# A Mamba block and a mixture of experts on eight cores: the first stage of TensorE reordered, and B of the last two chunks broadcast from memory

## The chip, the cores and the metric

The kernel runs on all 8 cores of one Trainium2 chip. Each core computes one batch of 512 tokens with 128 features; the weights are the same on every core and nothing is exchanged. The metric is device time in microseconds of the slowest core. The engines are TensorE (PE; PEld are its weight loads), VectorE (DVE), ScalarE (ACT), GpSimd (POOL) and SyncE (SP, which here only issues DMAs).

## The reference

```python
x  = x + LN(attn(LN(x)))            # LN without gain, over 128 features
x  = x + LN(ffn(LN(x)))
# attn: xn = LN(x)*g + b;  xi, z = split(xn @ W_in)          (256 channels each)
#   xc = silu(causal_conv4(xi) + conv_b)
#   dt_lo, Bm, Cm = split(xc @ W_xp, [8, 24])                (8, 16 and 16 columns)
#   delta = softplus(dt_lo @ W_dt + dt_bias);  A = -exp(A_log)
#   h_t = h_{t-1} * exp(delta_t A) + (delta_t xc_t) B_t      (256 channels x 16 states)
#   y_t = h_t . C_t + xc_t * D_skip;   out = (y * silu(z)) @ W_out + input
# ffn: softmax over the 2 best of 8 router logits, then
#   sum_e w_e * (relu(x @ W1[e] + b1[e]) @ W2[e] + b2[e])    (128 -> 512 -> 128)
```

## The kernel before

Channels lie on the partitions in two halves of 128 (`NH` = 2), time lies along the free dimension. The 512 tokens are four chunks `c` of 128, the 16 states are eight pairs `p` (`NP` = 8). One pair of one chunk goes through five engines:

- ScalarE computes the decays `exp(delta A)` into `aring` (line 633).
- TensorE spreads two rows of B over 128 partitions, with a matmul of a selector `pick` against the rows in `xd`, into the PSUM bank `vb[i % 3]` (`spread_b`, line 840), two pairs ahead.
- VectorE multiplies that by `du` = delta * xc in place (`drive`, line 1080), adds the state carried over from the chunk before (line 1103), and scans (line 1094) into `hst` in SBUF.
- GpSimd multiplies `hst` by C, which is broadcast from a small buffer in memory into `cb` (`product_of`, line 531), and for some pairs adds the two states (line 536); both results go to `pring`.
- TensorE transposes and sums `pring` into `ypsum` (`sum_states`, line 864), to which `skip` adds xc * D_skip as a product with diagonal matrices `diag` (line 852).

After a chunk's eighth pair VectorE gates the sum (`gate`, line 1109). Then come the output projection, two normalizations, the router and the eight experts of that chunk, woven into the pairs of the next two chunks: `layer1` (line 927) and `layer2` (line 943) on TensorE, `relu` (line 681) on ScalarE, `add_expert` (line 1153) on VectorE.

Every engine runs a program in a fixed order, written out by loops over (chunk, pair, quarter), 32 steps a chunk. Tables say at which step of which chunk something else is put in: `PREPARE` for the work on the tokens of chunks 1 to 3 (convolution `half_conv`, gate `gate_in`, `x_dbl`, step sizes `time_steps`), which runs during chunk 0; `BEHIND`, `LAYER1`, `HIDDEN`, `LAYER2`, `EXPERT` for the output and the experts. `KEEP` puts idle products (line 747 and 751, 128x512, each two instructions) at given steps. Engines meet only at semaphores: an engine that waits holds back all that stands behind it in its own order. SyncE issues its DMAs in order as well and waits before some of them.

The stage ahead of chunk 0 (head) has chunk 0's own transpose, convolution and `x_dbl(0)`, then `first_step`: the product of `W_dt` (8 rows) with the 8 rows of `xdc` (line 814), which gives chunk 0's delta.

## Time and profile before

| | |
|---|---|
| three runs | 134.81, 135.01, 135.51 us |
| profiled execution | 134.70 us, of which 132.7 us are the span of its slowest core, core 6 |
| spans of the eight cores | 129.7 to 132.7 us |
| busy on core 6 | PE 87%, ACT 74%, DVE 69%, POOL 57% |
| granted TensorE clock | 0.997 to 1.000 on all cores |

The span runs from a core's first to its last instruction; the 2.0 us that the execution takes beyond it lie around it. Times in the rows are microseconds from the start of each core's own span. A matmul of f32 is recorded as two instructions, one of the spread as a single one; a transpose is one. `x8` behind a row of the timeline counts instructions merged into it.

### The profile page before, as it was taken

Reading aid. Unit: us, or ns where it says so; the run is one execution under the profiler, and the core shown is the slowest. Engines: PE = TensorE matmul, PEld = TensorE weight load, DVE = VectorE, ACT = ScalarE, POOL = GpSimd, SP = SyncE. Lnnn points to the kernel's source line nnn. Section 1 sums busy time; section 2 is a strip of 40 time slices with the busy share of each in tenths; the row PEclk is TensorE's granted clock in tenths of the full one; section 3 lists DMA queues with packets and bytes.
Section 4 is the critical chain, followed back from the end, with each engine's and each line's share of the span. In section 5 each row is a group of like instructions: output and inputs, shape, how many; then the busy total and the mean of one; then the engine's idle time right before and its main releaser. Section 6 shows DMA issues by size and latency. Waiting matters only on the chain.

```text
span 132.7 us, 2645 instructions; the slowest of 8 cores (129.7 to 132.7 us)
## 1 busy us (share of the span) xinstructions
PE 115.3 (87%) x817; PEld 100.3 (76%) x817; DVE 91.3 (69%) x238; ACT 98.5 (74%) x337; POOL 76.0 (57%) x124
## 2 busy tenths in 40 slices
PE   0517989999896989999999999899999899999980
PEld 0306747575565579999989899899999789999970
DVE  2294578276878869998789999969989524242252
ACT  3367799957897489997869999838999427709831
POOL 4027706976295967999708999972898600530000
PEclk9999999999999999999999999999999999999999
DMA  2650288400498979104500000000000000000001
GB/s 70 114 159 0 58 231 213 179 0 10 82 249 238 328 246 382 64 5 123 193 5 2 2 0 20 0 0 5 0 0 5 20 0 2 0 7 0 0 0 40
DMA packets 6397, 10.12 MB, mean 76 GB/s; under 512 B 1528, under 2 KB 3184, under 8 KB 6384
## 3 DMA queue, kind: packets, MB, share of 16 engines
q1 hardware_dynamic: 5964, 9.83, 25.2%
q10 hardware_dynamic: 420, 0.14, 0.4%
q8 instruction: 6, 0.10, 0.3%
q14 instruction: 7, 0.06, 0.2%
HBM read 9.67 MB, written 0.29 MB: 75 GB/s over the span
## 4 chain that ended last, share of the span: by engine, by line
PE 62%; DVE 14%; issue 8%; ACT 6%; POOL 4%; DMA 4%; SPq 1%; DVEq 0%; POOLq 0%
PE opsum L943 15%; PE hpsum L927 13%; PE ypsum L864 7%; DMA xs<-in_L_attn_x 4%; PE work L747 3%; PE hpsum L778 3%; PE vb L840 3%; PE ypsum L943 3%; PE vb L927 3%; DVE vb L1080 2%; DVE hst L1094 2%; PE work L806 2%; DVE stc L1013 2%; PE work L889 1%; PE opsum L795 1%
## 5 line engine op out<-in xcount | busy, mean ns | idle before, releaser
L531 POOL TENSOR_TENSOR pring<-hst,cb 128x512 f32<-128x512 f32 x32 | 40.8, 1276 | 10.3 <-DMA cb<-c_dram 6.7
L633 ACT ACTIVATE aring<-delta,Amat 128x127 f32<-128x127 f32 x128 | 41.0, 396 | 0.0
L1094 DVE TENSOR_TENSOR_SCAN hst<-aring,vb 128x512 f32<-128x512 f32 x32 | 38.8, 1213 | 1.1 <-ACT aring L633 1.1
L681 ACT ACTIVATE hb<-hpsum,b_cols 128x128 f32<-128x128 f32 x112 | 31.6, 380 | 1.4 <-PE hpsum L927 1.0
L927 PE MATMUL hpsum<-xft,w 128*128 128x128 f32 x224 | 30.3, 280 | 0.0
L943 PE MATMUL opsum<-w,hb 128*128 128x128 f32 x224 | 30.1, 278 | 0.1
L943 PEld LDWEIGHTS opsum<-w,hb 128*128 128x128 f32 x224 | 27.2, 192 | 0.4 <-issue 0.2
L927 PEld LDWEIGHTS hpsum<-xft,w 128*128 128x128 f32 x224 | 27.1, 192 | 0.4
L1080 DVE TENSOR_TENSOR vb<-du,vb 128x512 f32<-128x512 f32 x32 | 21.9, 688 | 4.2 <-PE vb L840 3.7
L1153 DVE SCALAR_TENSOR_TENSOR acc<-opsum,wr,acc 128x128 f32<-128x128 f32 x28 | 9.7, 345 | 10.7 <-PE opsum L943 6.8
L864 PE MATMUL ypsum<-ident,pring 128*128 128x128 f32 x100 | 15.8, 276 | 0.0
L840 PE MATMUL vb<-xd,pick 88*128 88x128 f32 x64 | 14.5, 318 | 1.0 <-DVE hst L1094 1.0
L864 PEld LDWEIGHTS ypsum<-ident,pring 128*128 128x128 f32 x100 | 11.6, 141 | 2.6 <-issue 1.4
L840 PEld LDWEIGHTS vb<-xd,pick 88*128 88x128 f32 x64 | 10.6, 212 | 3.1 <-DVE hst L1094 2.4
L536 POOL TENSOR_TENSOR pring<-pring 128x256 f32<-128x256 f32 x14 | 10.2, 729 | 1.1
L495 POOL TENSOR_SCALAR ex<-lg,mx 128x8 f32<-128x8 f32 x4 | 1.4, 348 | 16.4 <-DVE mx L1132 16.4
L778 PE MATMUL hpsum<-xnT,wconv 128*128 128x384 f32 x16 | 7.7, 622 | 0.0
L573 ACT ACTIVATE rsc<-mvc 128x1 f32<-128x1 f32 x8 | 1.6, 205 | 7.0 <-DVE mvc L1018 7.0
L778 PEld LDWEIGHTS hpsum<-xnT,wconv 128*128 128x128 f32 x16 | 3.7, 252 | 1.8 <-issue 0.9
L465 POOL TENSOR_TENSOR wconv<-win,conv_raw 128x128 f32<-128x128 f32 x8 | 3.8, 514 | 1.7 <-DVE xn L1031 1.7
L681 ACT ACTIVATE hb<-vb,b_cols 128x128 f32<-128x128 f32 x16 | 4.4, 374 | 0.5 <-PE opsum L943 0.5
L747 PE MATMUL work<-idle 128*128 128x512 f32 x10 | 4.7, 602 | 0.0
(139 smaller groups left out, 147.9 us busy)
## 6 DMA issues: line engine op xcount, KB each, us to landing
cb<-c_dram SPq DMA_DIRECT2D x8, 512.0 KB, 6.2
w<-in_L_ffn_W SPq DMA_DIRECT2D x2, 1024.0 KB, 9.9
conv_raw<-in_L_attn_conv_w SPq DMA_DIRECT2D x1, 512.0 KB, 5.0
out_x<-xo SPq DMA_DIRECT2D x4, 64.0 KB, 1.5
xs<-in_L_attn_x SPq DMA_DIRECT2D x1, 192.0 KB, 4.8
win<-in_L_attn_W_in ACTq DMA_DIRECT2D x1, 128.0 KB, 2.7
wz<-in_L_attn_W_in SPq DMA_DIRECT2D x1, 128.0 KB, 4.9
wout<-in_L_attn_W_out SPq DMA_DIRECT2D x1, 128.0 KB
```

The lines of the kernel that those rows point to most:

```text
L531: pool.tensor_tensor(pring[:, i % RP, :, :, :], hst[:, 2 * p:2 * p + 2, :, :], cb[:, c % CBUF, 2 * p:2 * p + 2, :].unsqueeze(2).broadcast_ ...
L536: pool.tensor_tensor(pring[:, i % RP, 0, :, :], pring[:, i % RP, 0, :, :], pring[:, i % RP, 1, :, :], ALU.add).then_inc(p_ready, 1)
L633: act.activation(aring[:, i % RA, s, h, 1:P], delta[:, h, c * P + 1:(c + 1) * P], ACT.Exp, scale=Amat[:, h, n:n + 1]).then_inc(exp_done, 1)
L681: last = act.activation(hb[:, i % HID, f, :], hidden_bank(c, e)[:, f * P:(f + 1) * P], ACT.Relu, bias=b1_cols[:, u:u + 1])
L778: last = pe.matmul(hpsum[h][:, 0:REST], wconv[:, k, h * P:(h + 1) * P], xnT[:, k + P:k + T], start=(k == 0), stop=(k == TAPS - 1))
L840: last = pe.matmul(vb[i % VB][:, s, NH - 1, :], pick[:, n:n + 1].broadcast_to([XR, P]), xd[:, span(c)], start=True, stop=True)
L864: last = pe.matmul(ypsum[:, h * P:(h + 1) * P], pring[:, i % RP, s, h, :], ident[:, :], is_transpose=True, start=False, stop=(p == NP - 1 ...
L927: last = pe.matmul(hidden_bank(c, e)[:, f * P:(f + 1) * P], w1[:, e, f * P:(f + 1) * P], xft[:, c, :], start=True, stop=True)
L943: last = pe.matmul(bank[:, 0:D], hb[:, (E * c + e) % HID, f, :], w2[:, e, f, :], start=(f == 0), stop=(f == FC - 1))
L1080: dve.tensor_tensor(v, du[:, :, span(c)].unsqueeze(1).broadcast_to([P, 2, NH, P]), v[:, :, NH - 1, :].unsqueeze(2).broadcast_to([P, 2, NH, ...
L1094: dve.tensor_tensor_scan(hst[:, 2 * p:2 * p + 2, :, :].rearrange("p s h t -> p (s h t)"), aring[:, i % RA, :, :, :].rearrange("p s h t -> ...
L1153: dve.scalar_tensor_tensor(out=acc[:, c, :], in0=expert_bank(c, e)[:, 0:D], scalar=wr[:, c, e:e + 1], in1=acc[:, c, :], op0=ALU.mult, op1= ...
```

## The change

Five things, of which the diff shows the core.

1. `W_dt` stands in a tile of 48 rows whose other 40 are zero, and is multiplied with all 48 rows of `xdc`. (The router weights and b2 are widened to 128 rows in the same way.) VectorE zeroes the three tiles at its very start, and two DMAs wait for that.
2. One idle product of 128x128 (`fill(0)`) stands between `x_dbl(0)` and `first_step`.
3. `gate_in(0)` goes to step 3, ahead of the spread of pair 3, and the idle products that `KEEP` lists for steps 5, 6 and 7, which the condition `p > 1` left out, are now issued.
4. `skip` transposes `xcd` = xc * D_skip, which GpSimd computes: chunk 0 ahead of the pairs, where it used to make `diag`, and chunks 1 to 3 at step 27 of chunk 0. `skip(0)` moves from step 5 to step 11.
5. Chunks 2 and 3 have no `spread_b`. SyncE stores their B rows to memory and loads them broadcast into `bb` in SBUF (four DMAs of 512 KB). `drive` reads `bb` there. `xd` is kept for two chunks.

```diff
- 'pe_gate0': 4,
+ 'pe_gate0': 3,
+ 'pool_skip': 27}
...
-            sp.dma_start(wdt[:, :], W_dt).then_inc(wdt_loaded, 16)
+            sp.wait_ge(step_zeroed, 1)
+            sp.dma_start(wdt[DT_ROW:DT_ROW + RANK, :], W_dt).then_inc(wdt_loaded, 16)
...
+            def load_b(c):
+                if c == FROM_MEMORY:
+                    sp.wait_ge(b_stored, 16)
+                for part in range(PARTS):
+                    ns = slice(part * NST // PARTS, (part + 1) * NST // PARTS)
+                    sp.dma_start(bb[:, c - FROM_MEMORY, ns, :].rearrange("p n t -> p (n t)"),
+                                 b_dram[c - FROM_MEMORY, ns].rearrange("n t -> (n t)").partition_broadcast(P)
+                                 ).then_inc(b_loaded[c - FROM_MEMORY][part], 16)
...
             load_c(1)
+            store_b()
             load_w1(1)
             load_w2(0)
+            load_b(2)
             load_c(2)
             load_w2(1)
+            load_b(3)
             load_c(3)
...
+            def skip_input(g):
+                if g == 0:
+                    pool.wait_ge(late_copied, 1)
+                pool.wait_ge(xc_ready, NH * (g + 1))
                 for h in range(NH):
-                    last = pool.tensor_scalar(diag[:, h, :], ident[:, :], late_cols[:, DSC + h:DSC + h + 1], None, ALU.mult)
-                last.then_inc(diag_made, 1)
+                    last = pool.tensor_scalar(xcd[:, h, group(g)], xc[:, h, group(g)], late_cols[:, DSC + h:DSC + h + 1], None,
+                                              ALU.mult)
+                last.then_inc(skip_scaled, 1)
...
                 for h in range(NH):
-                    pe.matmul(ypsum[:, h * P:(h + 1) * P], xc[:, h, span(c)], diag[:, h, :], start=(h == 0), stop=False,
-                              skip_group_check=True)
+                    pe.matmul(ypsum[:, h * P:(h + 1) * P], xcd[:, h, span(c)], ident[:, :], is_transpose=True, start=(h == 0),
+                              stop=False, skip_group_check=True)
...
             x_dbl(0)
+            fill(0)
             first_step()
+            fill(1)
...
-                            if VB <= ahead < NP * NCH:
+                            if VB <= ahead < NP * FROM_MEMORY:
                                 spread_b(ahead // NP, ahead % NP)
                         others(c, 4 * p + q)
-                        if q == 1 and p == 1 and c == 0:
-                            pe.wait_ge(idle_zeroed, 1)
+                        if q == 3 and p == 2 and c == 0:
                             skip(c)
...
-                        if c > 0 or p > 1:
+                        if c > 0 or p > 0:
                             keep_busy(STEPS * c + 4 * p + q)
...
-                dve.wait_ge(b_filled, i + 1)
                 v = vb[i % VB][:, :, :, :]
+                if c < FROM_MEMORY:
+                    dve.wait_ge(b_filled, i + 1)
+                    b = v[:, :, NH - 1, :]
+                else:
+                    if p % (NP // PARTS) == 0:
+                        dve.wait_ge(b_loaded[c - FROM_MEMORY][p // (NP // PARTS)], 16)
+                    dve.wait_ge(scan_done, i - VB + 1)
+                    b = bb[:, c - FROM_MEMORY, 2 * p:2 * p + 2, :]
                 dve.tensor_tensor(v, du[:, :, span(c)].unsqueeze(1).broadcast_to([P, 2, NH, P]),
-                                  v[:, :, NH - 1, :].unsqueeze(2).broadcast_to([P, 2, NH, P]), ALU.mult).then_inc(drive_done, 1)
+                                  b.unsqueeze(2).broadcast_to([P, 2, NH, P]), ALU.mult).then_inc(drive_done, 1)
```

TensorE's order in the head, before, from `x_dbl(0)` (L806) to the last part of the convolution (L778); L840 is the spread, L795 the gate, L852 the skip, L747 idle products, L864 the sums:

```order
L806 MATMUL work<-xc,wxp 88x128 x2
L814 MATMUL opsum<-xdc,wdt 128x128 x2
L840 MATMUL vb<-xd,pick 128x128 x6
L778 MATMUL hpsum<-xnT,wconv 128x384 x2
L840 MATMUL vb<-xd,pick 128x128 x2
L795 MATMUL opsum<-wz,xnT 128x256 x2
L852 MATMUL ypsum<-diag,xc 128x128 x2
L840 MATMUL vb<-xd,pick 128x128 x2
L778 MATMUL hpsum<-xnT,wconv 128x384 x4
L747 MATMUL work<-idle 128x512 x2
L864 MATMUL ypsum<-ident,pring 128x128 x2
L840 MATMUL vb<-xd,pick 128x128 x2
```

The same place in the changed kernel, where the lines are L845, L853, L879, L812, L829, L892, L781 and L904:

```order
L845 MATMUL work<-xc,wxp 88x128 x2
L835 MATMUL hpsum<-idle 128x128
L853 MATMUL opsum<-xdc,wdt 128x128 x2
L879 MATMUL vb<-xd,pick 128x128 x6
L812 MATMUL hpsum<-xnT,wconv 128x384 x2
L829 MATMUL opsum<-wz,xnT 128x256 x2
L879 MATMUL vb<-xd,pick 128x128 x2
L781 MATMUL work<-idle 128x512 x3
L879 MATMUL vb<-xd,pick 128x128 x2
L812 MATMUL hpsum<-xnT,wconv 128x384 x4
L781 MATMUL work<-idle 128x512 x2
L892 MATMUL ypsum<-ident,xcd 128x128 x2
```

The gate has moved ahead of the spread of pair 3, and three idle products stand where gate and skip stood, ahead of the spread of pair 4.

GpSimd's order at the end of chunk 0 in the changed kernel (du for chunk 1, then products L561 and carried states L520):

```order
L513 TENSOR_TENSOR du<-delta,xc 128x2x128
L507 TENSOR_SCALAR xcd<-xc,late_cols 128x384
L507 TENSOR_SCALAR xcd<-xc,late_cols 128x384
L520 TENSOR_TENSOR carried<-a_first,hst 128x24
L561 TENSOR_TENSOR pring<-hst,cb 128x512
L520 TENSOR_TENSOR carried<-a_first,hst 128x8
L561 TENSOR_TENSOR pring<-hst,cb 128x512
```

The two L507 are new; the carried states for chunk 1 and the products of pairs 6 and 7 now stand behind them.

VectorE in chunk 2 of the changed kernel, from a drive to the next but one:

```order
L1132 TENSOR_TENSOR vb<-du,bb 128x512
L1146 SCALAR_TENSOR_TENSOR hst<-aring,vb 128x512
L1155 TENSOR_TENSOR vb<-vb,carried 128x4
L1205 SCALAR_TENSOR_TENSOR acc<-opsum,wr,acc 128x128
L1132 TENSOR_TENSOR vb<-du,bb 128x512
```

Nothing has moved here; the drive's second operand has gone from `vb` in PSUM to `bb` in SBUF, so that it has two operands in SBUF.

## Rows read from the trace of the kernel before

**Rows 1.** The page: shares of the chain that ended last.
```profile
PE 62%; DVE 14%; issue 8%; ACT 6%; POOL 4%; DMA 4%; SPq 1%; DVEq 0%; POOLq 0%
```

**Rows 2.** Spans and granted clocks of the cores.
```profile
core 5: 129.7 us, clock 1.000
core 6: 132.7 us, clock 0.998
```

**Rows 3.** Timeline, TensorE, core 6: start us, duration us, instruction, count, idle before.
```profile
12.68 1.19 PE L814 MATMUL opsum<-xdc,wdt 8*128 8x128 f32 x4 [0.42 <-issue]
...
18.53 0.69 PE L840 MATMUL vb<-xd,pick 88*128 88x128 f32 x2 [0.52 <-DVE hst L1094]
19.01 2.01 PE L795 MATMUL opsum<-wz,xnT 128*128 128x256 f32 x4
...
22.00 3.29 PE L778 MATMUL hpsum<-xnT,wconv 128*128 128x384 f32 x8
```

**Rows 4.** Timeline, TensorE, core 5, the same place.
```profile
17.85 1.08 PE L795 MATMUL opsum<-wz,xnT 128*128 128x256 f32 x4
...
19.56 2.79 PE L778 MATMUL hpsum<-xnT,wconv 128*128 128x384 f32 x8
22.19 1.88 PE L747 MATMUL work<-idle 128*128 128x512 f32 x4
```

**Rows 5.** Timeline, ScalarE, core 6.
```profile
31.38 0.48 ACT L606 ACTIVATE xdc<-work 48x384 f32<-48x384 f32 x1 [0.69 <-PE work L806]
```

**Rows 6.** Timeline, ScalarE, core 5.
```profile
28.73 0.48 ACT L606 ACTIVATE xdc<-work 48x384 f32<-48x384 f32 x1 [0.69 <-PE work L806]
```

**Rows 7.** Timeline, GpSimd, core 6, end of chunk 0.
```profile
34.64 0.72 POOL L483 TENSOR_TENSOR du<-delta,xc 128x256 f32<-128x256 f32 x1 [1.45 <-ACT delta L620]
36.45 0.27 POOL L490 TENSOR_TENSOR carried<-a_first,hst 128x24 f32<-128x24 f32 x1 [1.10 <-ACT a_first L640]
```

**Rows 8.** Groups by line and shape: busy us, mean ns, idle before.
```profile
L531 POOL TENSOR_TENSOR pring<-hst,cb 128x512 f32<-128x512 f32 x32 | 40.8, 1276 | 10.3 <-DMA cb<-c_dram 6.7 <-DVE hst L1094 1.9 <-PE ypsum L864 1.4
...
L478 POOL TENSOR_SCALAR diag<-ident,late_cols 128x128 f32<-128x128 f32 x2 | 1.4, 691 | 0.0
```

**Rows 9.** Timeline, core 1, around 14.1 us.
```profile
13.98 0.57 POOL L465 TENSOR_TENSOR wconv<-win,conv_raw 128x128 f32<-128x128 f32 x1
...
14.10 0.61 DVE L1068 TENSOR_TENSOR du<-delta,xc 128x128 f32<-128x128 f32 x1
```

**Rows 10.** The two instructions of L1068 on core 6: ns min/median/max.
```profile
L1068 DVE TENSOR_TENSOR du<-delta,xc x2: 293/307/321, 14.3 to 14.6; 128x128 f32<-128x128 f32 x2
```

**Rows 11.** Busy us (count) by engine in two stretches, core 6, granted clock.
```profile
core 6: us, PE busy (x) PEld busy (x) DVE busy (x) ACT busy (x) POOL busy (x), PEclk, DMA share, GB/s
73.00:84.40 11.40, 11.30 (x98) 10.90 (x97) 10.74 (x22) 10.94 (x42) 10.69 (x15) 1.00 0.02 6
57.00:105.80 48.80, 47.43 (x407) 45.71 (x405) 42.96 (x110) 41.17 (x157) 38.00 (x54) 1.00 0.08 26
```

**Rows 12.** Timeline, VectorE and GpSimd, core 6, end of chunk 2.
```profile
79.74 0.34 DVE L1169 SCALAR_TENSOR_TENSOR xo<-acc,rso,x 128x128 f32<-128x128 f32 x1
...
79.85 1.37 POOL L531 TENSOR_TENSOR pring<-hst,cb 128x512 f32<-128x512 f32 x1
...
80.27 0.69 DVE L1080 TENSOR_TENSOR vb<-du,vb 128x512 f32<-128x512 f32 x1
...
82.39 1.28 POOL L531 TENSOR_TENSOR pring<-hst,cb 128x512 f32<-128x512 f32 x1
...
84.42 0.42 DVE L1109 TENSOR_TENSOR ygt<-ypsum,gz 128x256 f32<-128x256 f32 x1 [0.26 <-PE ypsum L864]
```

**Rows 13.** Timeline, TensorE, core 6, chunk 2.
```profile
76.30 0.42 PE L840 MATMUL vb<-xd,pick 88*128 88x128 f32 x2
76.56 1.10 PE L943 MATMUL opsum<-w,hb 128*128 128x128 f32 x8
```

**Rows 14.** DMA issues: count, KB each, median us to landing.
```profile
cb<-c_dram SPq DMA_DIRECT2D x8, 512.0 KB, 6.2
```

More of the change, by code:

```diff
@@ L16 @@
 EXP_LN_TABLES, SILU_TABLES, SOFTPLUS_TABLES = "natural_log_exp_and_others", "silu_and_others", "softplus"
+FILL = [1, 0]
 KEEP = {5: 1,
@@ L63 @@
  'pe_dt': 21,
- 'act_soft': 10}
+ 'act_soft': 10,
+ 'pool_skip': 27}
 LEAD = {0: 7, 1: 3, 2: 2, 3: 1}
@@ L213, in mamba_moe_kernel @@
     FIRST, LAST = 0, NCH - 1
+    FROM_MEMORY, PARTS = 2, 2
     ctx = ExitStack()
@@ L259, in mamba_moe_kernel @@
         xc = sb("xc", [P, NH, T])
+        xcd = sb("xcd", [P, NH, T])
         gz = sb("gz", [P, NCH, DI])
-        xd = sb("xd", [XR, T], F32R)
+        xd = sb("xd", [XR, FROM_MEMORY * P], F32R)
         xdc = sb("xdc", [C_ROW + NST, T])
@@ L268, in mamba_moe_kernel @@
         cb = sb("cb", [P, CBUF, NST, P])
+        bb = sb("bb", [P, NCH - FROM_MEMORY, NST, P])
         aring = sb("aring", [P, RA, 2, NH, P])
@@ L328, in mamba_moe_kernel @@
         dt_filled, delta_ready, du_ready = sem("dt_filled"), sem("delta_ready"), sem("du_ready")
-        c_stored = sem("c_stored")
+        c_stored, b_stored = sem("c_stored"), sem("b_stored")
+        b_loaded = [[sem(f"b_loaded{c}{part}") for part in range(PARTS)] for c in range(FROM_MEMORY, NCH)]
         c_loaded = [sem(f"c_loaded{k}") for k in range(CBUF)]
@@ L401, in load_w2, with store_b @@
                 sp.dma_start(w2[:, es, :, :], W2[es].rearrange("e (f p) n -> p e f n", p=P)).then_inc(w2_loaded[k], 16)
+            def store_b():
+                sp.dma_start(b_dram.rearrange("c n t -> n c t"),
+                             xdc[RANK:RANK + NST, FROM_MEMORY * P:T].rearrange("n (c t) -> n c t", t=P)).then_inc(b_stored, 16)
+            def load_b(c):
[6 more added lines that the diff above has]
+                                 ).then_inc(b_loaded[c - FROM_MEMORY][part], 16)
             def store_c(g):
@@ L422, in _ @@
             sp.dma_start(brb[:, :], b_router.partition_broadcast(P)).then_inc(ffn_loaded, 16)
-            sp.dma_start(b2s[:, :], b2).then_inc(ffn_loaded, 16)
+            sp.wait_ge(bias_zeroed, 1)
+            sp.dma_start(b2s[0:E, :], b2).then_inc(ffn_loaded, 16)
             load_w1(0)
@@ L542, in others @@
                         step_input(k)
+                if c == 0 and s == PREPARE["pool_skip"]:
+                    skip_input(1)
                 for k, at in ((c - 2, s + STEPS), (c - 1, s)):
@@ L548, in others @@
                                 stage_of(k)
-            skip_weights()
+            skip_input(0)
             for c in range(NCH):
@@ L667, in turn_weights @@
                 act.wait_ge(wrT_filled, c + 1)
-                act.activation(wrT[:, span(c)], work[0:E, 0:P], ACT.Copy).then_inc(wrT_ready, 1)
+                if c == 0:
+                    act.wait_ge(route_zeroed, 1)
+                act.activation(wrT[0:E, span(c)], work[0:E, 0:P], ACT.Copy).then_inc(wrT_ready, 1)
             def begin_sum(c):
@@ L796, in gate_in, with fill @@
                 last.then_inc(z_filled, 1)
+            def fill(k):
+                pe.wait_ge(idle_zeroed, 1)
+                for _ in range(FILL[k]):
+                    pe.matmul(hpsum[0][:, 0:P], idle[:, 0:P], idle[:, 0:P], start=True, stop=True)
             def x_dbl(g):
@@ L813, in first_step @@
                 for h in range(NH):
-                    last = pe.matmul(opsum[:, h * P:(h + 1) * P], wdt[:, h * P:(h + 1) * P], xdc[DT_ROW:DT_ROW + RANK, span(0)],
+                    last = pe.matmul(opsum[:, h * P:(h + 1) * P], wdt[:, h * P:(h + 1) * P], xdc[:, span(0)],
                                      start=True, stop=True)
@@ L825, in time_steps @@
                     last = pe.matmul((hpsum[1] if h == 0 else opsum)[:, 0:REST], wdt[:, h * P:(h + 1) * P],
-                                     xdc[DT_ROW:DT_ROW + RANK, P:T], start=True, stop=True)
+                                     xdc[:, P:T], start=True, stop=True)
                 last.then_inc(dt_filled, 1)
@@ L844, in skip @@
             def skip(c):
+                if c < 2:
+                    pe.wait_ge(skip_scaled, c + 1)
                 if c == 0:
-                    pe.wait_ge(diag_made, 1)
                     pe.wait_ge(xnT_ready, 2)
@@ L1052, in split_xdbl @@
             def split_xdbl(g):
-                n = P if g == 0 else REST
+                n = P if g == 0 else (FROM_MEMORY - 1) * P
+                to = span(0) if g == 0 else slice(P, FROM_MEMORY * P)
                 dve.wait_ge(xd_filled, g + 1)
@@ L1058, in split_xdbl @@
                     dve.wait_ge(xdc_ready, g + 1)
-                dve.tensor_copy(xd[:, group(g)], work[0:XR, 0:n]).then_inc(xd_high, 1)
+                dve.tensor_copy(xd[:, to], work[0:XR, 0:n]).then_inc(xd_high, 1)
                 dve.wait_ge(xd_high, g + 1)
-                dve.tensor_tensor(xd[LOW_ROW:XR, group(g)], work[LOW_ROW:XR, 0:n],
-                                  xd[LOW_ROW:XR, group(g)].bitcast(F32), ALU.subtract).then_inc(xd_ready, 1)
+                dve.tensor_tensor(xd[LOW_ROW:XR, to], work[LOW_ROW:XR, 0:n], xd[LOW_ROW:XR, to].bitcast(F32), ALU.subtract
+                                  ).then_inc(xd_ready, 1)
             def first_step_input():
```

17 lines of the change are left out of this document (10 added, 7 removed).

## The prediction

> **What bounds the kernel now.** I read the chain that ended last first: TensorE has 62% of it, VectorE 14% [rows 1]. An average over stages says little, so next the busy times of two stretches. From 57.0 to 105.8 us, where chunks 1 to 3 are scanned, TensorE is busy 47.43 of 48.80 us, VectorE 42.96 and GpSimd 38.00; from 73.0 to 84.4, with the second half of chunk 2, they are busy 11.30, 10.74 and 10.69 of 11.40 [rows 11]. The reader is to see that here three engines are full at once: VectorE has 0.66 us to spare in 11.40, and whatever gives TensorE room soon meets VectorE.
>
> Then the cores beside each other, since the metric is the slowest. Core 5 spans 129.7 us, core 6 132.7 [rows 2]. The timelines of TensorE tell why. The four instructions of the gate product took 2.01 us on core 6 and 1.08 on core 5 [rows 3, 4], the 1.2 and the 2.4 GHz level, though the granted clock is close to 1 on both [rows 2]: the granted clock does not show this level, the duration of equal instructions does. On core 5 TensorE was at the upper level from the gate on, at 17.85 us; on core 6 the second convolution still needed 3.29 us for eight instructions where core 5 needed 2.79. Before this, core 6 had a wait of 0.42 ahead of the W_dt product at 12.68 and one of 0.52 at 18.53 [rows 3]. ScalarE copies `xdc` of the later chunks at 28.73 on core 5 and at 31.38 on core 6 [rows 5, 6]: 2.65 us, nearly the whole difference of the spans. So the head is bound by TensorE on the slow core.
>
> **The head, edit by edit.** The 48 rows do not change the number of columns that TensorE streams, and the zeroing runs on VectorE before the first tokens arrive: nothing. The idle product goes into the wait of 0.42 [rows 3]. I take the head's order to raise TensorE's level by 18.5 us on every core, as on core 5. The gate product now goes ahead of the spread of pair 3, which cannot start before 18.53 (it waits for the scan). From there on at the upper level: spread 0.3, three idle products at two instructions of 0.43 each = 2.6 (four took 1.88; the eight before them took 2.79 but the next began 2.63 after them, so a group ends with a tail of 0.16, and 1.72 / 4 = 0.43 [rows 4]), spread 0.3, so the second convolution starts at 21.7 in place of 22.00 [rows 3]. It takes 2.63 on core 5 (19.56 to 22.19 [rows 4]) against 3.1: 0.5 gained. The two transposes of the skip cost 0.2 here. The gain at the copy of `xdc` is 0.3 + 0.5 - 0.2 = 0.6 us on core 6: the idle products eat most of what the clock gives, and cores like 5 lose their lead, which the metric does not see.
>
> The new `skip_input(1)` on GpSimd goes the other way. It stands behind `du` (ends 35.36) and ahead of the carried states (36.45, after 1.10 us of waiting [rows 7]). No row has a scaling of 384 columns; the bounds for one are 0.69, which 128 columns took, and 1.28, the two-operand product of 512 [rows 8]. I take 1.1, nearer the longer for its length, so 2.2 for two. Half is covered by the wait of 1.10; the other 1.1 moves carried states, the products of pairs 6 and 7, and with them the first gate. Net: +1.1 - 0.6 = **+0.5 us** at chunk 0's gate. Bounds: -0.6 where it is hidden, and 2.6 - 1.1 - 0.6 = +0.9. The smaller split of `xd` on VectorE saves about half a microsecond that waits for GpSimd's du anyway: nothing.
>
> **The spreads of chunks 2 and 3.** Sixteen pairs of instructions leave TensorE. One holds it 0.26 us (76.30 to the next at 76.56 [rows 13]): 4.1 us of its time. But they lie where VectorE is full: it spares 0.66 us in 11.40 and 5.84 in all 48.80 [rows 11], and most of the latter is in the waits for the router's chain, which has no spread in it. I count **-0.7**, bounds 0 and -2.
>
> **The drives with two operands in SBUF.** This is the cost that the rest does not show. Before, a drive reads `du` in SBUF and B in PSUM. Which rows have two operands of VectorE in SBUF, beside a running GpSimd instruction that reads SBUF too? `du` of chunk 0 on core 1: started at 14.10 while GpSimd's product ran from 13.98 to 14.55, it took 0.61 us [rows 9]; on core 6 the same instruction took 0.29 to 0.32 [rows 10]. So it stood still for 0.30 of the 0.45 us that GpSimd had left: the last 0.15 of a GpSimd instruction do not hold it. And in turn: `xo` reads `acc` and `x1` from SBUF at 79.74, and GpSimd's product of 79.85 took 1.37 in place of 1.28 [rows 8, 12]. They exclude each other.
>
> By the Trainium skill ("SBUF — State Buffer", Who interferes with whom) a VectorE instruction with two SBUF inputs and a GpSimd one that reads SBUF take turns, and the second one blocks until the first has ended. The trace agrees on the turns, not on the last 0.15 us. With that rule alone each wait would be the whole rest of the GpSimd instruction, 0.64 on average, and the sum over sixteen below 16 x 0.78 x 0.64 = 8.0 us.
>
> Sixteen drives become such instructions. GpSimd is busy 38.00 of 48.80 us, 78% [rows 11], mostly in products of 1.28 [rows 8]. A drive that meets one at random waits half of it less 0.15: 0.49. 16 x 0.78 x 0.49 = 6.1 us. The stretch at the end of chunk 2 can be followed singly, with exclusion as in rows 9. The two drives before the rows shown just slip in behind GpSimd, but each keeps it from reading for over 0.5 (all but 0.15 of a drive's 0.69), so I have GpSimd 0.8 late at 79.74. There `xo` meets the late addition: +0.45. The drive of 80.27 then meets the product of pair 6, whose start stood at 79.85 [rows 12]: about +1.0. The last product, at 82.39, waits for the scan behind it and for the drive between: +1.7, and so the gate at 84.42 [rows 12]. 1.7 for five drives would be 5.4 for sixteen. Some of it falls into waits that VectorE has today (5.84 us in the stretch), so I take **+4.7 us**, under both. Bounds: 6.1 less two thirds of 5.84 = 2.2 below; 8.0 above, if nothing falls there.
>
> A late drive makes late the scan behind it on VectorE, GpSimd's product, the sum and the gate. Behind the gate stand the projection, the router and the experts of that chunk; the tail after chunk 3's gate has no slack of its own, so the delay arrives at the end. `load_b` adds four transfers of 512 KB; they land in about 6.2 us like those of `cb` [rows 14] and are issued long before 57: covered.
>
> **The sum**, against the profiled execution: 134.7 + 0.5 - 0.7 + 4.7 = 139.2 us. It lay 0.3 under the median of the runs shown, 135.01, so the prediction for the median is **139.5 us**. Its own range: 134.7 - 0.6 - 2.0 + 2.2 = 134.3 to 134.7 + 0.9 + 8.0 = 143.6, where not all ends meet: 136 to 142.
>
> **The rivals.** (a) VectorE and GpSimd do not hinder each other in the drives. Against it rows 9; for it that a drive writes to PSUM, which `du` does not, and that one such row is thin. Then 4.7 falls away and TensorE's gain reaches its bound: 135.0 + 0.5 - 2.0 = 133.5, or 133 if the skip hides too. This ends on the other side; it decides from the point where a drive beside a running GpSimd product keeps its 0.69 us [rows 12]. (b) The turns exist but fall into idle time of VectorE and are paid by TensorE's freed time: 135.0 within 0.5. Against it that VectorE is 94% busy where five of them lie. (c) B's transfers push the second half of `W2` back, by at most one landing of 6.2 us [rows 14]; part of it would be seen at `layer2` of expert 4, some 2 us on top: 141.5. For it: the load of chunk 2's B stands on SyncE's queue ahead of it. Against: SyncE issues all of them long before expert 4 of chunk 0 is due. (d) TensorE, now waiting for VectorE, falls back to 1.2 GHz in chunks 2 and 3. For it: on core 6 the level stayed low across waits of only 0.42 and 0.52 [rows 3]. Against it: that was a start from the lower level, and TensorE is 97% busy in this stretch today [rows 11]. If it fell for 5 us of work: +2.5, 142.
>
> **Chances.** The forecast 66%, (a) 15%, (b) 9%, (c) 6%, (d) 4%. What a measurement of this kernel can tell from no change is 0.5%, 0.7 us. Faster: (a) and a part of (b), 18%. Same: 6%. Slower: 76%. For 8 in 10 the range takes in (c), (d) and, at its lower end, the edge of (a): 133.4 to 142.0 us.
>
> **What would show it.** Right: drives from `bb` whose mean is well over 0.69 us, up to 1.7 for single ones, while those of chunks 0 and 1 keep 0.69; GpSimd's products of chunks 2 and 3 with a mean over 1.35; TensorE with idle time released by VectorE and GpSimd between 57 and 110 us; on all cores the gate product of the head at 1.1 us or at least the second convolution at 2.8; the first gate half a microsecond later on core 6; two scalings of about 1.1 us. Wrong: drives that stay at 0.69 us throughout, which alone would leave (a). I would be wrong in size if GpSimd, held back, comes to stand in step with VectorE so that the drives fall between its products.

## The result, and the profile after

The changed kernel took 142.51 us, the kernel before 134.91 beside it: ratio 1.056, 95% interval 1.048 to 1.064. A second measurement gave 143.56 against 134.96, 1.063 (1.058 to 1.068). So the change costs 7.6 to 8.5 us, where 4.5 were forecast (139.5 against 135.0), and both times lie above the range of the prediction, which ends at 142.0. Any execution can fall into a slower state, in which a group of cores takes some per cent longer, and every time and ratio here is taken over the others (the time is a median, the ratio an average, so the two can differ by some tenths of a per cent). The rows below come from the profiled execution of the second measurement (143.56 us).

The page of the changed kernel, clocks in 40 slices and the chain's shares, which answer to [rows 1]:

```profile
span 141.4 us, 2597 instructions; the slowest of 8 cores (138.0 to 141.4 us)
...
PEclk9999999999985799999999999559999999999998
...
PE 50%; DVE 15%; POOL 13%; issue 8%; ACT 8%; DMA 3%; SPq 1%; POOLq 0%; DVEq 0%
```

GpSimd's share of the chain went from 4 to 13%, TensorE's from 62 to 50, and the slowest core's TensorE clock fell twice. The cores (compare [rows 2], where both clocks are close to 1):

```profile
core 0: 138.3 us, clock 0.985
...
core 4: 141.4 us, clock 0.947
...
core 7: 138.3 us, clock 1.000
```

Core 7, whose clock never fell, is still 5.6 us slower than the slowest core before. Core 4 ends another 3.1 us later, although its first gate came 1.2 us earlier (table of gates below): the falls of its clock cost it 4.3 us. The groups of core 0 answer to [rows 8] and [rows 10]: busy us, mean ns, idle before.

```profile
L561 POOL TENSOR_TENSOR pring<-hst,cb 128x512 f32<-128x512 f32 x32 | 42.3, 1326 | 10.2 <-DMA cb<-c_dram 5.8 <-DVE hst L1146 3.0 <-PE ypsum L904 1.3
L1132 DVE TENSOR_TENSOR vb<-du,bb 128x512 f32<-128x512 f32 x16 | 14.2, 888 | 0.0
L566 POOL TENSOR_TENSOR pring<-pring 128x256 f32<-128x256 f32 x14 | 11.6, 826 | 1.1
L1132 DVE TENSOR_TENSOR vb<-du,vb 128x512 f32<-128x512 f32 x16 | 10.9, 687 | 4.4 <-PE vb L879 3.5 <-POOL du L513 0.8
L507 POOL TENSOR_SCALAR xcd<-xc,late_cols 128x384 f32<-128x384 f32 x2 | 2.5, 1242 | 0.0
```

The drives that read `bb` take 888 ns on average, those that read PSUM 687 as ever; GpSimd's products rose from 1276 to 1326 over all four chunks, so by about twice that in the two chunks concerned. Single instructions at chunk 2's gate, core 0, VectorE and GpSimd, answer to [rows 12]:

```profile
85.09 0.80 DVE L1132 TENSOR_TENSOR vb<-du,bb 128x512 f32<-128x512 f32 x1
...
88.61 0.42 DVE L1161 TENSOR_TENSOR ygt<-ypsum,gz 128x256 f32<-128x256 f32 x1 [1.29 <-PE ypsum L904]
88.95 1.55 DVE L1132 TENSOR_TENSOR vb<-du,bb 128x512 f32<-128x512 f32 x1
```

```profile
84.07 1.26 POOL L561 TENSOR_TENSOR pring<-hst,cb 128x512 f32<-128x512 f32 x1
85.41 1.05 POOL L566 TENSOR_TENSOR pring<-pring 128x256 f32<-128x256 f32 x1
...
88.68 1.27 POOL L561 TENSOR_TENSOR pring<-hst,cb 128x512 f32<-128x512 f32 x1
```

The drive of 88.95 stood still for 1.55 - 0.69 = 0.86 us, while the product had 88.68 + 1.27 - 88.95 = 1.00 left: all but 0.14 of it, close to the 0.15 worked out from [rows 9]. In turn the addition of 85.41, beside a drive that ended at 85.89, took 1.05 in place of 0.73.

Then TensorE at the same gate, on core 4, where everything stands some 2 us later:

```profile
85.63 0.38 PE L904 MATMUL ypsum<-ident,pring 128*128 128x128 f32 x2
87.93 0.44 PE L904 MATMUL ypsum<-ident,pring 128*128 128x128 f32 x2 [1.92 <-POOL pring L566]
...
91.05 0.66 PE L919 MATMUL work<-ident,ygt 128*128 128x128 f32 x2 [0.61 <-DVE ygt L1161]
91.51 1.91 PE L983 MATMUL opsum<-w,hb 128*128 128x128 f32 x8
```

Eight such instructions take 1.06 us on core 0, the level of 2.4 GHz; here, behind breaks of 1.92 and 0.61 us, they take 1.91, the level of 1.2 GHz. Core 0 had the same breaks (1.91 and 0.61) and kept its level. The windows of both cores:

```profile
core 4: us, PE busy (x) PEld busy (x) DVE busy (x) ACT busy (x) POOL busy (x), PEclk, DMA share, GB/s
39.00:49.00 10.00, 8.44 (x26) 4.75 (x25) 5.64 (x17) 3.96 (x15) 7.40 (x9) 0.66 0.94 305
...
88.00:97.00 9.00, 8.39 (x47) 7.76 (x48) 5.00 (x15) 3.07 (x12) 6.32 (x8) 0.62 0.01 2
```

```profile
core 0: us, PE busy (x) PEld busy (x) DVE busy (x) ACT busy (x) POOL busy (x), PEclk, DMA share, GB/s
...
88.00:97.00 9.00, 7.12 (x59) 6.51 (x59) 7.39 (x22) 5.05 (x20) 5.11 (x7) 1.00 0.01 2
57.00:112.00 55.00, 46.10 (x380) 42.43 (x379) 47.90 (x112) 42.30 (x162) 45.02 (x55) 1.00 0.16 49
```

TensorE, 97% busy in [rows 11], is now busy 46.10 of 55, 84%; GpSimd rose from 38.00 to 45.02 us for the same three chunks, and what it stands still in a turn counts as busy.

### The profile page after: what moved, and what is told of

Same layout as the page of the kernel before. It is cut to its first block, busy times and chain, and to the rows that moved or that the text cites. A ratio compares the mean times of both kernels' runs of the same rounds, so it can differ in the third digit from the quotient of the medians.

```text
span 141.2 us, 2597 instructions; the slowest of 8 cores (138.8 to 141.2 us)
## 1 busy us (share of the span) xinstructions
PE 117.9 (83%) x785; PEld 99.2 (70%) x785; DVE 95.0 (67%) x241; ACT 98.1 (70%) x337; POOL 84.2 (60%) x126
## 4 chain that ended last, share of the span: by engine, by line
PE 51%; DVE 15%; POOL 13%; ACT 9%; issue 9%; DMA 2%; POOLq 0%; DVEq 0%; ACTq 0%
PE opsum L983 10%; PE hpsum L967 8%; POOL pring L561 5%; PE hpsum L812 5%; PE ypsum L904 4%; PE hpsum L785 4%; DVE vb L1132 4%; ACT aring L665 3%; PE work L781 3%; DVE hst L1146 3%; PE ypsum L983 3%; PE vb L967 3%; ACT hb L715 2%; PE vb L879 2%; DMA xs<-in_L_attn_x 2%
## 5 line engine op out<-in xcount | busy, mean ns | idle before, releaser
L561 POOL TENSOR_TENSOR pring<-hst,cb 128x512 f32<-128x512 f32 x32 | 42.4, 1329 | 9.6 <-DVE hst L1146 3.6
L983 PE MATMUL opsum<-w,hb 128*128 128x128 f32 x224 | 31.0, 283 | 0.4 <-ACT hb L715 0.2
L904 PE MATMUL ypsum<-ident,pring 128*128 128x128 f32 x100 | 16.7, 283 | 6.1 <-POOL pring L566 3.2
L904 PEld LDWEIGHTS ypsum<-ident,pring 128*128 128x128 f32 x100 | 11.8, 144 | 9.3 <-POOL pring L561 4.4
L1132 DVE TENSOR_TENSOR vb<-du,bb 128x512 f32<-128x512 f32 x16 | 13.8, 861 | 0.0
L1132 DVE TENSOR_TENSOR vb<-du,vb 128x512 f32<-128x512 f32 x16 | 10.9, 687 | 4.0 <-PE vb L879 3.1
L566 POOL TENSOR_TENSOR pring<-pring 128x256 f32<-128x256 f32 x14 | 11.6, 828 | 1.1
L879 PE MATMUL vb<-xd,pick 88*128 88x128 f32 x32 | 7.6, 336 | 0.0
L781 PE MATMUL work<-idle 128*128 128x512 f32 x16 | 7.5, 602 | 0.0
L688 ACT ACTIVATE yg<-work 128x256 f32<-128x256 f32 x4 | 1.5, 384 | 8.1 <-PE work L919 8.1
L812 PE MATMUL hpsum<-xnT,wconv 128*128 128x384 f32 x16 | 7.1, 581 | 0.0
L879 PEld LDWEIGHTS vb<-xd,pick 88*128 88x128 f32 x32 | 5.4, 216 | 1.5 <-issue 1.2
L785 PE MATMUL hpsum<-idle 128*128 128x512 f32 x8 | 6.1, 907 | 0.0
```

Source lines behind the costliest of these rows:

```text
L561: pool.tensor_tensor(pring[:, i % RP, :, :, :], hst[:, 2 * p:2 * p + 2, :, :], cb[:, c % CBUF, 2 * p:2 * p + 2, :].unsqueeze(2).broadcast_ ...
L781: pe.matmul(work[:, :], idle[:, 0:P], idle[:, :], start=True, stop=True)
L785: pe.matmul(hpsum[1][:, :], idle[:, 0:P], idle[:, :], start=True, stop=True)
L812: last = pe.matmul(hpsum[h][:, 0:REST], wconv[:, k, h * P:(h + 1) * P], xnT[:, k + P:k + T], start=(k == 0), stop=(k == TAPS - 1))
L879: last = pe.matmul(vb[i % VB][:, s, NH - 1, :], pick[:, n:n + 1].broadcast_to([XR, P]), xd[:, span(c)], start=True, stop=True)
L904: last = pe.matmul(ypsum[:, h * P:(h + 1) * P], pring[:, i % RP, s, h, :], ident[:, :], is_transpose=True, start=False, stop=(p == NP - 1 ...
```

## The experiments

All ratios are to runs of the kernel before on the same chip. A label such as e5 names a kernel of the experiments, in the order in which they were planned. The starts of the four gates (VectorE, `ygt`) carry most of what follows; they are read from the timelines:

| kernel, core | gates of chunks 0 to 3 (us) | gaps |
|---|---|---|
| before, 6 | 40.11, 61.91, 84.42, 105.83 | 21.8, 22.5, 21.4 |
| edits 1 to 3 (e5), 4 | 40.98, 62.45, 84.78, 105.86 | 21.5, 22.3, 21.1 |
| changed without edit 4 (e6), 0 | 40.02, 62.36, 86.95, 110.39 | 22.3, 24.6, 23.4 |
| changed, spreads kept (e3), 0 | 41.75, 64.09, 88.72, 112.17 | 22.3, 24.6, 23.5 |
| changed, 7 | 41.73, 64.07, 88.65, 112.07 | 22.3, 24.6, 23.4 |
| changed, 4 | 40.49, 65.44, 90.48, 115.16 | 25.0, 25.0, 24.7 |

**Head alone, memory alone.** e1 takes out every part of edit 5; e2 adds edit 5 alone to the kernel before.

```diff
-                            if VB <= ahead < NP * FROM_MEMORY:
+                            if VB <= ahead < NP * NCH:
```

> The first four edits alone, with B of all chunks spread by TensorE and no load of B. The prediction gave these edits +0.5 us (skip scalings +1.1, head -0.6): 135.4 us. Rival: they cost more than was said. In the changed kernel the two scalings took 1.25 us each, the first gate of core 6 came at 41.86 in place of 40.11, and the granted clock of several cores fell already at 41 to 48 us, before any drive read B from memory: then 137 us or more, and the fall of the clock at 41 to 48 us is seen here too.

Measured 136.20 us, 1.012 (1.010 to 1.015): +1.6. The rival holds in its mechanism, the clock fell on six of eight cores between 41 and 49 us; its 137 us was too much.

> The kernel before with the fifth edit alone: B of chunks 2 and 3 from memory, the head as before. The prediction gave it +4.7 - 0.7 = +4.0: 138.9 us. If the whole of the 8.0 us were due to it, 142.9. If the fall of the clock at 88 to 97 us comes from TensorE waiting in these chunks, it is seen here too, on several cores.

Measured 140.26 us, 1.042 (1.038 to 1.045): +5.7. Between 36 and 115 us the clock fell on one core of eight only (core 3), not on several, so most of this is not the clock.

**Spreads kept; loads only.** In e3 TensorE spreads all pairs and the drive waits for that, but reads `bb`. In e4 the transfers stay and the drive reads PSUM.

```diff
-                    dve.wait_ge(scan_done, i - VB + 1)
+                    dve.wait_ge(b_filled, i + 1)
                     b = bb[:, c - FROM_MEMORY, 2 * p:2 * p + 2, :]
```

> The changed kernel with the sixteen spreads of chunks 2 and 3 still made by TensorE, while the drives read B from SBUF. TensorE's work of before and the drives' two SBUF operands together. If VectorE and GpSimd taking turns is the cost, this is as slow as the changed kernel, 142.9 us, or up to 1 us slower, with drives of 0.86 us. If the cost is that TensorE has too little to do and its clock falls in chunk 2 and 3, the spreads give it work, the clock stays at 1.00 after 57 us and the time is 2 us or more lower, 141 us or less.

Measured 141.53 us, 1.052 (1.049 to 1.055). Against e1 that is +5.3 us by the two operands alone. From 57 to 115 us the clock held at 1.00 on all cores. The changed kernel is slower than this by 0.4% in the first measurement, whose interval overlaps, and by 1.0% in the second, whose interval does not: taking the spreads from TensorE gained nothing and lost 0.6 to 1.5 us. Where the clock holds, the gates show that nothing was gained: core 7 of the changed kernel and core 0 of e3 have the same gaps within 0.05 us.

> The changed kernel with B of chunks 2 and 3 stored and loaded as there, and the drives waiting for it, but the drives read B from PSUM where TensorE spreads it, as in the kernel before. If the transfers are hidden, its time is that of the four head edits alone within 0.5 us; if they push the second half of W2 or of C back, it is 1 to 2 us slower than that.

Measured 136.19 us, 1.012 (1.009 to 1.015), the same as e1: the transfers are hidden. The clock fell on seven cores between 41 and 49 us with all spreads in place, so that early fall does not need them gone.

**Without edit 4.** `diag` is made as before and `skip` multiplies with it; e5 without, e6 with B from memory.

```diff
-            skip_input(0)
+            skip_weights()
```

> Edits 1 to 3 without edit 4: the skip goes through diagonal matrices as before, made by GpSimd ahead of the pairs, and no B from memory. Theory: edit 4 is the whole cost of the head. Its two scalings held GpSimd 2.48 us from 34.43 on one core, the sums of pairs 6 and 7 came late, TensorE then had breaks of 0.38, 0.56 and 0.43 us before the gate and its clock fell. Without it the granted clock stays at 1.00 from 36 to 57 us on every core and the time is 134.0 us, 0.6 under the kernel before. Rival: the order of TensorE's head costs it, and it stays at 136.2 us.

Measured 134.39 us, 0.998 (0.994 to 1.001). Against e1, edit 4 costs 1.5%, 2.0 us, and without it the clock stays at 1.00 from 36 to 57 us on all cores.

> The changed kernel without edit 4 (skip through diagonal matrices as before). If each part adds up: 134 + 5.5 = 139.5 to 140 us, with no fall of the clock at 41 to 48 us. If the fall at 88 to 97 us comes from the missing spreads alone, it is still seen here and the time is about 141 us; if it needs the earlier one or the lateness of chunk 0, it is not.

Measured 140.46 us, 1.040 (1.035 to 1.044): 5.7 us above e5, 3.1 us below the changed kernel. The early fall was still there on three cores (2, 4 and 7), and on 2 and 7 the late one too; that it would be absent was wrong.

**One operand in SBUF.**

```diff
-                dve.tensor_tensor(v, du[:, :, span(c)].unsqueeze(1).broadcast_to([P, 2, NH, P]),
-                                  b.unsqueeze(2).broadcast_to([P, 2, NH, P]), ALU.mult).then_inc(drive_done, 1)
+                    dve.tensor_tensor(v, v, b.unsqueeze(2).broadcast_to([P, 2, NH, P]), ALU.mult).then_inc(drive_done, 1)
```

> The changed kernel, but the drives of chunks 2 and 3 multiply B from SBUF with what stands in their own PSUM bank and leave du out, so that they have one operand in SBUF; the same elements are read and written, the transfers stay. If two SBUF operands of VectorE are what makes drives and GpSimd take turns, these drives take 0.69 us again, GpSimd's products 1.28, and the time is 136.5 us, or up to 1 lower with TensorE freed of the spreads. If it is the reading of the freshly broadcast tile, or the write into PSUM beside GpSimd, they stay at 0.86 us and the time at 142 us.

Measured 137.16 us, 1.015 (1.012 to 1.019). Its groups:

```profile
L561 POOL TENSOR_TENSOR pring<-hst,cb 128x512 f32<-128x512 f32 x32 | 40.6, 1270 | 9.9 <-DMA cb<-c_dram 4.8 <-DVE hst L1148 2.6 <-PE ypsum L904 2.2
...
L1132 DVE TENSOR_TENSOR vb<-vb,bb 128x512 f32<-128x512 f32 x16 | 11.1, 694 | 0.0
```

694 and 1270 ns: drives and products no longer hold each other, though the tile, the transfers and the writes to PSUM are those of the changed kernel. Of the 8.5 us 6.4 are gone. This shows the cause of the largest part.

0.4 us are left over e1, with no spreads and no turns in the drives. They are a turn of another instruction. Chunk 3's gap is 22.2 us on all eight cores, 21.1 in e1, and `xo`, which reads `acc` and `x1` from SBUF, explains it; core 0 of e1, then of e7:

```profile
103.99 0.35 DVE L1195 SCALAR_TENSOR_TENSOR xo<-acc,rso,x 128x128 f32<-128x128 f32 x1
```

```profile
104.23 2.52 POOL L561 TENSOR_TENSOR pring<-hst,cb 128x512 f32<-128x512 f32 x2
105.48 1.42 DVE L1223 SCALAR_TENSOR_TENSOR xo<-acc,rso,x 128x128 f32<-128x128 f32 x1
```

In e7 it took 1.42 to 1.44 us on every core, beside GpSimd's products (the row has two, one behind the other). In e5 it met a product on cores 0 and 2 only (1.46), and these two have a last gap of 22.2 us, the other six 21.1. So one turn at the wrong place costs a whole microsecond of the span, in kernels without `bb` too.

**The changed kernel again.**

> The changed kernel itself again, so that the parts are compared on one chip: 142.0 to 142.9 us.

Measured 143.56 us, 1.063 (1.058 to 1.068), 0.7 over the expectation. Seven cores had the fall between 36 and 57 us, four of them (2 to 5) also the one between 85 and 115 us, which cost 0.8 us of the last two gaps on core 5 and 1.7 on core 4; core 7 had none. In the first measurement six cores had that late fall, in e3, with the spreads kept, none.

The traces also tell which cores lose most. On eight of the 32 cores profiled in e1, e4 and the two profiles of the changed kernel the fall was long (a granted clock of 0.66 between 39 and 49 us, 0.83 or 1.00 on the others). They are exactly the eight whose gate product in the head took 1.03 or 1.04 us in place of up to 1.91, those whose TensorE had reached the upper level first. In the changed kernel these cores (core 4 in the second measurement, 1, 4 and 7 in the first) are also the slowest. Why it is so was not tried.

**One chunk from memory.**

```diff
-    FROM_MEMORY, PARTS = 2, 2
+    FROM_MEMORY, PARTS = 3, 2
```

> Edits 1 to 3, and B from memory for chunk 3 alone: eight drives with two operands in SBUF in place of sixteen. In the runs so far two of a chunk's drives lie ahead of the gate of the chunk before it and cost 0.9 us there, the rest cost 2.3 us up to its own gate. So the gate of chunk 2 comes 0.9 later than without, that of chunk 3 another 2 to 2.3: 134.4 + 3 = 137.4 us. If TensorE's missing spreads and its clock were the cost, it would be 135 to 136 us.

Measured 138.01 us, 1.025 (1.019 to 1.031): 3.6 us over e5, somewhat more than half of 5.7. On core 0 the last two gaps are 23.6 and 23.4 us, 1.3 and 2.4 more than on core 4 of e5, where 0.9 and 2 to 2.3 were expected. Five cores also had a fall between 85 and 115 us.

**Where edit 4's cost comes from.** e9 puts each scaling into a wait of GpSimd; e14 does so in the changed kernel.

```diff
- 'pool_skip': 27}
+ 'pool_skip': [20, 23]}
```

> Edits 1 to 4 without B from memory (136.2 us so far), but the two scalings of 384 columns put into two waits that GpSimd has in that kernel: one ahead of the product of pair 5 (a wait of 1.26 us), one ahead of du of chunk 1 (1.45 us), in place of both behind du. If edit 4 costs only by what it makes late, the first gate comes 1.2 us earlier after the copy of xdc (8.7 us after it in place of 10.05), the clock stays at 1.00 at 41 to 48 us and the time is 134.4 us. If GpSimd's added work or the transposes cost by themselves, it stays at 136 us.

Measured 133.45 us, 0.991 (0.988 to 0.994). GpSimd on core 4 of e1, then of e9:

```profile
33.73 0.73 POOL L493 TENSOR_TENSOR du<-delta,xc 128x256 f32<-128x256 f32 x1 [1.45 <-ACT delta L632]
34.43 2.48 POOL L487 TENSOR_SCALAR xcd<-xc,late_cols 128x384 f32<-128x384 f32 x2
36.87 0.27 POOL L500 TENSOR_TENSOR carried<-a_first,hst 128x24 f32<-128x24 f32 x1
```

```profile
30.70 2.48 POOL L486 TENSOR_SCALAR xcd<-xc,late_cols 128x384 f32<-128x384 f32 x2
33.14 1.27 POOL L541 TENSOR_TENSOR pring<-hst,cb 128x512 f32<-128x512 f32 x1
34.70 0.72 POOL L493 TENSOR_TENSOR du<-delta,xc 128x256 f32<-128x256 f32 x1 [0.29 <-ACT delta L634]
36.52 0.27 POOL L500 TENSOR_TENSOR carried<-a_first,hst 128x24 f32<-128x24 f32 x1 [1.09 <-ACT a_first L654]
```

The same 2.48 us of work, now in front of a wait: the carried states again wait 1.09 us for ScalarE, as in [rows 7], and the clock holds. Both ran next to each other ahead of the product of pair 5: the second one's step lies there too, and not ahead of du as the expectation had it.

> The changed kernel with the two scalings in GpSimd's waits and nothing else changed. Edit 4 cost 2.0 us without B from memory and 3.1 us with it. If both are the lateness of GpSimd and the fall of TensorE's clock that follows, this kernel runs as the one with diagonal matrices, 140.4 us or up to 1 us faster, and the clock falls on fewer cores. If the fall at 88 to 97 us comes from the missing spreads alone, it is seen on as many cores as in the changed kernel, and the time is 141.5 us.

Measured 140.30 us, 1.039 (1.032 to 1.047), the same as e6; the clock fell on one core only, core 4, at both places. So all of edit 4's cost, 2.0 us alone and 3.1 with B from memory, is GpSimd's lateness with the falls that follow it.

**The head.** e10 leaves the three idle products of steps 5 to 7 out of e5; e12 takes the 48 rows and the idle product ahead of `first_step` out of e5; e15, and e18 again, do both. The widened router weights and b2 stay in all of them.

```diff
-                        if c > 0 or p > 0:
+                        if c > 0 or p > 1:
...
-FILL = [1, 0]
+FILL = [0, 0]
...
-        wdt = sb("wdt", [C_ROW + NST, DI])
+        wdt = sb("wdt", [RANK, DI])
```

> Edits 1 to 3 (134.4 us so far) without the three idle products at steps 5 to 7. By the prediction these cost 2.6 us of TensorE's time in the head and eat most of what the clock gives: then the second convolution starts up to 2.6 us earlier, chunk 0's gate 1 to 2 us earlier, and the time is 132.5 to 133.5 us. Rival: without them the convolution waits for other things or TensorE stays at 1.2 GHz on some cores, and it stays at 134.4 us or is slower.

Measured 132.40 us, 0.984 (0.979 to 0.988), the fastest kernel of this study.

> Edits 1 to 3 (134.4 us so far) with W_dt over 8 rows as before and no idle product between x_dbl(0) and first_step; the gate's place and the idle products of steps 5 to 7 stay. If the 48 rows and that product are what raises TensorE to 2.4 GHz at the gate product, it needs 2.0 us on most cores here, and the time rises to 135 us. If they do nothing, as the columns that it streams are the same, the durations and the time stay at 134.4 us.

Measured 134.92 us, 1.002 (0.999 to 1.005), 0.6 us over e5 with intervals that just overlap. The gate product took 1.0 to 1.9 us here and in e1, so its level is not what the 48 rows change. But between 30 and 40 us the clock fell on four cores (2, 4, 5, 7), and in e5 on none.

> The kernel with edits 1 to 3 and no idle products at steps 5 to 7 (0.984 of the time before), with W_dt over 8 rows and no idle product ahead of it, so that of the head's edits only the place of the gate product and of the skip is left. If the order alone makes the gain, it is again at 0.984. If the 48 rows and the idle product keep TensorE's clock up, then without idle products to help the second convolution runs at 1.2 GHz on some cores and the time is 0.995 or more.

Measured 134.17 us, 0.992 (0.987 to 0.996). Two cores (0 and 1) ran the eight instructions of the second convolution in 4.53 us, where all cores of e10 needed 2.79.

> The kernel with the order alone (8 rows, no idle product, none at steps 5 to 7) a second time. In its first profile two of eight cores ran the second convolution in 4.53 us, where all eight cores of the kernel with 48 rows and the idle product ran it in 2.79. If these two edits are what carries TensorE's level, one core or more is at about 4.5 us again, and the time is again 0.4 to 1% above the other's 0.984 to 0.988.

Measured 133.49 us, 0.990 (0.982 to 0.998), and the second convolution took 2.79 on all eight cores: what e15 showed there did not come again. Instead the clock fell between 30 and 40 us on four cores (1, 2, 5, 6), as in e12. TensorE on core 5 of this kernel, then of e10:

```profile
31.05 0.80 PE L837 MATMUL opsum<-xdc,wdt 8*128 8x384 f32 x2
...
34.07 4.50 PE L754 MATMUL work<-idle 128*128 128x512 f32 x6
```

```profile
30.49 0.80 PE L838 MATMUL opsum<-xdc,wdt 48*128 48x384 f32 x2
33.51 2.84 PE L755 MATMUL work<-idle 128*128 128x512 f32 x6
```

It falls some 2 us behind the large products of `W_dt`, which keep TensorE busy as long with 8 rows as with 48 (0.80 us). Counted over the traces: with 8 rows and without the idle product the clock fell between 30 and 40 us on 8 of 24 cores (4 in e12, 0 in e15, 4 in e18), with both edits on 0 of 40 (e5, e10, e13, e16, e17). The second convolution was slow on 2 of 24 (e15) against 1 of 40 (core 5 of e17, 4.50 us), too few to tell. But the 8 rows do not bring the fall by themselves: the kernel before and e2 have them too, with no idle product and the old order, and none of their 16 cores had it. So in the new order the two edits keep the clock up in that stretch; which of the two, and whether more than a half per cent of time comes of it, stays open, as the intervals of e10, e15, e16 and e18 touch or overlap.

**What the wide b2 did.** Edits 1 to 3 hide a gain that no run was made for. TensorE near the end, core 6 of the kernel before, then core 4 of e5:

```profile
120.09 0.48 PE L911 MATMUL work<-b2s,wrT 8*128 8x128 f32 x2
120.50 2.05 PE L927 MATMUL hpsum<-xft,w 128*128 128x128 f32 x16
```

```profile
119.85 0.39 PE L924 MATMUL work<-b2s,wrT 128*128 128x128 f32 x2
120.07 1.95 PE L940 MATMUL hpsum<-xft,w 128*128 128x128 f32 x16
```

With 8 rows the b2 product holds TensorE 0.41 us up to the next one, with 128 rows 0.22. From the last gate to the end of the span it is 26.8 to 26.9 us on the 16 cores of the kernel before and e2, and 26.2 to 26.3 on all cores of every kernel with the wide tiles. The wide b2 and router weights are all that differs in this stretch, so that they bring this half microsecond is likely; it was not tried alone.

**Both repairs, and the best one again.**

> The two repairs of the head together: scalings of the skip in GpSimd's waits, and no idle products at steps 5 to 7, without B from memory. Alone they gave 0.991 and 0.984 of the time of the kernel before, where edits 1 to 3 gave 0.998. If they add up: 0.977, 131.5 us. Rival: the idle products' place and GpSimd's waits are the same slack, and it stays at 0.984, 132.4 us.

Measured 132.90 us, 0.986 (0.978 to 0.993): 0.977 lies outside the interval, they do not add up.

> The kernel with edits 1 to 3 and without the idle products of steps 5 to 7 a second time, on one chip with the next one: 0.984 of the time before again. In its trace the gates stood at 37.7 to 38.5 us on all cores.

Measured 132.78 us, 0.988 (0.983 to 0.992).

> The same with the skip through the scaled input, scaled in GpSimd's waits, a second time. The first time it had 0.986 with an interval of 0.978 to 0.993, and gates at 37.9 to 39.1 us. If GpSimd's scalings are hidden and bring nothing, it is within 0.5% of the one before it.

Measured 132.73 us, 0.988 (0.982 to 0.994): equal. e10 and e16, one kernel measured twice, are 1.6 and 1.2% under the kernel before, and simpler than e13. Why GpSimd's scalings help by 0.7% in e9 (its interval and that of e5 just touch) and not in e17 was not tried.

## Why the prediction fell short

The sign and the main mechanism, the drives with two SBUF operands, were right; the size was not, and the time lay above the range. Three terms of the sum failed: the drives were discounted by a slack that was not there, the spreads were given a gain and brought a loss, and the scalings of the skip were priced without the fall of TensorE's clock behind them.

| term | forecast | measured |
|---|---|---|
| order, 48 rows, idle products (edits 1 to 3) | -0.6 | -0.3 (e5; -0.8 to +0.1) |
| scalings of the skip (edit 4) | +1.1 | +2.0 (e1 less e5) |
| drives with two SBUF operands | +4.7 | +5.3 (e3 less e1) |
| spreads leave TensorE | -0.7 | 0 where the clock holds, +0.6 to +1.5 in the time |

**The drives: mechanism shown, term too small by 0.6 to 0.8.** By the gaps of e6 against e5 the drives cost 0.9, 2.3 and 2.4 us, 5.5 in all. The prediction had followed five drives singly to 1.7 us and scaled that to 5.4, and then discounted it to 4.7 because VectorE had 5.84 us to wait. That step failed: no discount showed. Its other estimate, 6.1 us for drives that meet a product at random, was near the total for a wrong reason, and there luck helped. It counted VectorE's waits alone, and these came to 16 x (0.885 - 0.688) = 3.2 us on core 0 of e6, against e5. The rest stands on GpSimd, whose products and additions lost 32 x (1.328 - 1.279) + 14 x (0.827 - 0.729) = 2.9 us, and smaller instructions lost time too: `xh` rose from 800 to 1072 ns and `room` from 308 to 550 there, four of each. Not all of this delays a gate. The rule of the Trainium skill that the prediction weighed ("SBUF — State Buffer", Who interferes with whom) holds in these rows for the turns, in both directions; the measured wait is 0.14 us shorter than the rest of the other instruction.

**The spreads: wrong sign.** "I count -0.7, bounds 0 and -2" failed. TensorE's room was not used, and with the drives late it became breaks such as the 1.92 us above, behind which the clock fell on several cores. That is rival (d), given 4%. "TensorE is 97% busy in this stretch" was no argument against it: it held with the spreads and without the turns, and both go. It came out smaller than its +2.5: 0.5 and 1.3 in the last two gaps of core 4, against core 7. The 2.6 us that core 4 loses in chunk 1 are not of this term, as core 7 of e1 loses as much with all its spreads; they belong to edit 4. The bound of 142.0 took in each rival by itself, not the drives at full size together with (d), which is what came.

**Edit 4: the other failed step.** The scalings took 1.24 us each, not 1.1. From the copy of `xdc` to the first gate it is 10.05 us in e1 (40.52 - 30.47, core 4), 8.73 before (40.11 - 31.38, core 6): +1.3, near the +1.1. What was not seen is what came next: TensorE waited 0.38 and 0.56 us for the late products where it had waited for none, and its clock fell between 41 and 49 us. In e1 the gap between the first two gates is 21.5 us on core 0, 22.7 on core 2 and 24.1 on core 7: each step down costs 1.2 to 1.4 us. With the same scalings moved, the cost was gone (e9, e14).

**The head: number near, reason not.** The -0.6 was to be gained at the copy of `xdc`, with TensorE at the upper level by 18.5 us on every core. In e5 the gate product took 1.91 us on five of eight cores, so there it was still at the lower level, and the copies stand at 30.9 to 32.4 us, where they stood at 28.7 to 31.4 before: the slowest core lost 1.0. The -0.3 of the total came from elsewhere. The three gaps of e5 (core 4) are 0.8 us shorter together than before (core 6), and the stretch behind the last gate is 0.5 shorter, with the wide b2. What is near in the number is luck. The waits of 0.42 and 0.52, which the prediction gives for core 6's low level, explain nothing either, as core 5, which was at the upper level at 17.85, has both:

```profile
11.73 1.19 PE L814 MATMUL opsum<-xdc,wdt 8*128 8x128 f32 x4 [0.42 <-issue]
...
17.57 0.44 PE L840 MATMUL vb<-xd,pick 88*128 88x128 f32 x2 [0.52 <-DVE hst L1094]
```

**The wide tiles: missed.** "Nothing" was worked out from the columns alone. The 48 rows, or the idle product, decide in the new order whether the clock holds between 30 and 40 us (8 of 24 cores against 0 of 40), and the 128 rows of b2 were given no term.

**What held.** In the changed kernel all cores ran the second convolution in 2.8 us, so TensorE was at the upper level there. The idle products ate the gain (e10 gets it back), the drives from `bb` and the products beside them grew as forecast, and the transfers were covered, so (c) did not occur. Rival (a) fell with e3 and e7, rival (b) with the result and e3.

Head +1.7, memory +5.7 (e6 less e5) and 1.1 where both are made together give the 8.5 of the second measurement. That the last part is falls of the clock at both places of one core is read from core 4's gates; e14 shows that it goes with GpSimd's lateness. Why the clock falls on one core and not on another with the same breaks stays open; all that the traces show is that the cores that rose first in the head lose most.

## What to carry to other kernels

Moving an operand of VectorE from PSUM to SBUF is not free where GpSimd works on SBUF at the same time: count it on both engines, and do not discount it by the idle time of one of them unless that idle time has been found where the delay falls. Look at every such instruction, not only at those that the change touches: one `xo` cost a microsecond. An engine relieved of work that was not the bound gains nothing, and where it is TensorE, its new breaks can cost its clock. Here work on GpSimd belonged ahead of a wait, not behind it: the same 2.48 us cost 2 to 3 us or nothing. And a sum that comes out near may be made of terms that are not: compare it stretch by stretch.
